# The order of two stages changed: decays of the second group ahead of the mixture, and the mixture's side jobs at other units

### What does this kernel compute?

```python
x = x + attn0(layernorm(x))     # stage 1: gated linear recurrence
x = x + ffn0(layernorm(x))      # stage 2: mixture of 8 experts, all of them computed
x = x + attn1(layernorm(x))     # stage 3: delta rule
x = x + ffn1(layernorm(x))      # stage 4: soft mixture

def attn0(x):
    gate, u = split(x @ Wi.T); u = causal_conv(u) + conv_b
    forget, inp = split(u @ Wg.T + bg)
    alpha = exp(-8 * softplus(forget_base) * sigmoid(forget))
    xt = sqrt(1 - alpha**2 + 1e-6) * sigmoid(inp) * u
    h = scan(h * alpha + xt)
    return (gelu(gate) * h) @ Wo.T

def ffn0(x):
    cw = softmax(x @ w_router) * softmax(x @ w_gating / 0.1); cw /= sum(cw)
    return sum_e cw[e] * ((silu(x @ w_gate[e]) * (x @ w_up[e])) @ w_down[e])

def attn1(x):    # its keys, queries, decays and first inverse start inside stage 2
    k = normalise(x @ Wk.T + bk); alpha, beta = sigmoid(x @ Wa.T + ba), sigmoid(x @ Wb.T + bb)
    ...
```

### Which lines change?

It changes the order of work and the buffers that this order needs; what is computed stays the same, but for the root of one norm, which moves from ScalarE to GpSimd. In stage 1, G's second convolution comes ahead of F's output product, three of G's four gate products instead of two are made, G's first two decays (tanh, exp) run on ScalarE and one square on VectorE before the barrier, and weight splits and copies of selectors move to other places and engines. In the mixture, the head has one gate product of G left and waits for G's tanh later; and the units of nearly all side jobs are other ones, with a unit between a producer and its consumer where there was none (turned slots: turn 24, copy 25; squares, sums and masks of stage 3's start at units of their own). Banks change where two jobs would now meet in one. The diff, cut to its core:

```diff
         self.nc.tensor.matmul(self.bank["decays"][:, 0:4], self.incl, self.la, start=True, stop=True)
         self.nc.tensor.matmul(self.bank["decays"][:, 4:8], self.below, self.la, start=True, stop=True).then_inc(self.s["dec_ps"], 1)
+
+    def sum_between(self, pe):
         pe.wait_ge(self.s["G"], 1)
         pe.wait_ge(self.s["qT"], 1)
         for t in range(TPI):
@@ -403,6 +405,9 @@
...
         v.tensor_tensor(self.kk, self.k, self.k, ALU.mult).then_inc(s["step"], 1)
+
+    def sum_squares(self, dve):
+        v, s = self.nc.vector, self.s
         dve.wait_ge(s["step"], 2)
...
-        dve.wait_ge(s["DT"], 1)
-        v.tensor_tensor(tile3(self.DT), tile3(self.DT), along(self.beta), ALU.mult).then_inc(s["step"], 1)
+
+    def weigh_between(self, dve):
+        dve.wait_ge(self.s["DT"], 1)
+        self.nc.vector.tensor_tensor(tile3(self.DT), tile3(self.DT), along(self.beta), ALU.mult).then_inc(self.s["step"], 1)
+
+    def mask_between(self, dve):
+        v, s = self.nc.vector, self.s
...
         F.proj, G.proj = (banks[0], banks[3]), (banks[7], banks[4])
-        F.fg_bank, G.fg_bank = (banks[3], banks[0], banks[1], banks[2]), (banks[7], banks[6], banks[5], banks[1])
+        F.fg_bank, G.fg_bank = (banks[3], banks[0], banks[1], banks[2]), (banks[7], banks[6], banks[1], banks[6])
         for B in groups:
...
                     p.memset(B.xT[:, :, 0:TAPS - 1], 0.0).then_inc(s["padz"], 1)
+                p.memset(left["exponent"][:, :], -0.5).then_inc(s["minus"], 1)
                 pool.wait_ge(wi_in, 16)
+                pool.wait_ge(s["xn"], 1)
                 for c in range(2):
                     pool.wait_ge(taps_in[c], 16)
                     of_half = taps[:, c * TAPS * HC:(c + 1) * TAPS * HC].rearrange("p (k h) -> p k h", k=TAPS)
                     p.tensor_tensor(of_half, of_half, wi[:, HID + c * HC:HID + (c + 1) * HC].unsqueeze(1).to_broadcast([P, TAPS, HC]), ALU.mult).then_inc(s["taps"], 1)
                 staging.low(pool, p, 0)
+                pool.wait_ge(F.s["y"], 2)
                 staging.low(pool, p, 1)
+                staging.low(pool, p, 2, [0, 1])
+                pool.wait_ge(s["minus"], 1)
+                next_norm.inverse_root(pool, nc, 0, left["exponent"][:, :])
 
...
                 load_set(0, ACT.Sqrt)
+                act.wait_ge(ident_in, 16)
+                a.copy(kept["ident16"][:, :], ident)
+                select(1)
                 norm.square_root(act, nc, 0)
...
-                load_set(6, ACT.Sqrt)
-                select(1)
+                load_set(6, ACT.Exp)
+                staging.high(act, a.copy, 3)
+                add_bias(G, 1)
                 select(2)
-                next_norm.square_root(act, nc, 0)
-                add_bias(G, 1)
-                load_set(7, ACT.Exp)
-                a.copy(kept["ident16"][:, :], ident)
+                for c in range(2):
+                    G.decay(act, nc, c, c)
 
...
                 convolve(G, 0)
                 project(G)
+                convolve(G, 1)
                 pe.wait_ge(F.s["tanh"], 4)
                 recurrence_out(pe, nc, F, wo, F.bank[2]).then_inc(s["out_ps"], 1)
-                convolve(G, 1)
                 pe.wait_ge(s["u"], 4)
                 pe.wait_ge(s["gelu"], 4)
-                for c in range(2):
+                for c in range(3):
                     forget_input(nc, G, c)
 
...
                 staging.high(dve, v.tensor_copy, 0)
-                staging.high(dve, v.tensor_copy, 1)
 
                 F.square(dve, nc, 0)
+                staging.high(dve, v.tensor_copy, 1, [0, 1])
                 F.square(dve, nc, 1)
                 F.gate_input(dve, nc, 0)
+                staging.high(dve, v.tensor_copy, 1, [2])
                 F.gate_input(dve, nc, 1)
                 staging.high(dve, v.tensor_copy, 2)
...
-                staging.high(dve, v.tensor_copy, 3)
 
                 xs = X[:, 0:STEP]
                 dve.wait_ge(s["out_ps"], 1)
                 v.tensor_tensor(xs, xs, F.bank[2][:, :], ALU.add).then_inc(s["xadd"], 1)
                 dve.wait_ge(s["xadd"], 1)
-                next_norm.variance(dve, nc, X, 0)
-                next_norm.invert(dve, nc, 0)
-                next_norm.apply(dve, nc, X, XN, 0).then_inc(s["xn_next"], 1)
+                next_norm.variance(dve, nc, X, 0, -1)
+                G.square(dve, nc, 0)
+                next_norm.shift_on_vector(dve, nc, X, XN, 0).then_inc(s["xn_next"], 1)
                 dve.wait_ge(s["xn_next"], 1)
...
-        TURN, COPY = (None, 24), (None, 25)
-        LOGITS, CENTRE, EXPS, WEIGHTS, ROWS = ((1, 25), (2, 26), (3, 27), (4, 28), (8, 32))
-        SPREAD = (range(9, 25, 2), range(33, 41))
-        SLOTS_MEAN, SLOTS_ROOT, SLOTS_NORM, TURN_SLOTS = 30, 32, 34, 41
-
-        OUT, ADD, ROOT, NORM = 7, 8, 10, 14
-        SPLIT = {LATE_EXPERTS[k] * 3 + n: m + n for k, m in enumerate((4, 8, 14, 19)) for n in range(3)}
+        TURN, COPY = (None, 20), (None, 21)
+        LOGITS, CENTRE, EXPS, WEIGHTS, ROWS = ((1, 22), (2, 23), (3, 24), (4, 25), (9, 30))
+        SPREAD = ((10, 11, 13, 17, 18, 23, 27, 29), range(31, 39))
+        SLOTS_MEAN, SLOTS_ROOT, SLOTS_NORM = (17, 19), (17, 19), (19, 26)
+        TURN_SLOTS, COPY_SLOTS, SCALE_SLOTS, SPLIT_SLOTS = (24, 27), (25, 28), (29, 30), (31, 33)
+
+        OUT, ADD, VARIANCE, ROOT, NORM = 7, 8, 13, 13, 15
+        SPLIT = {LATE_EXPERTS[k] * 3 + n: m + n for k, m in enumerate((4, 7, 12, 20)) for n in range(3)}
         B, this_norm, slot_norm, staging = left["group"], left["norm"], left["slot_norm"], left["staging"]
-        WEIGH = FC0 + LAG + 2
-
-        NEXT = UNITS + WEIGH + 2
+
+        WEIGH = {10 if e == 0 else FC0 * e + FC0 + LAG + 1: e for e in range(STEPS * E0 - 2)}
+        ACCUMULATE = {FC0 * e + FC0 + LAG + 1: e for e in range(1, STEPS * E0 - 2)}
+
+        TURN_OUT, ADD_OUT, ROOT_OUT, SHIFT_OUT, NEXT = 38, 39, 39, 41, 42
         later_loads = 16 * (1 + len(LATER))
...
                 def turn(i):
                     if i:
                         pe.wait_ge(s["xn"], i)
-                        pe.wait_ge(s["cwb"], E0)
+                        pe.wait_ge(s["cwT"], 1)
                     for t in range(TPI):
...
-                    pe.wait_ge(s["cwb"], STEPS * E0)
-                    pe.wait_ge(s["sen"], STEPS)
+                    pe.wait_ge(s["ctr"], STEPS)
+                    pe.wait_ge(s["sen"], half + 1)
                     if half:
...
                     for t in range(TPI):
-                        last = product(nc, banks[1][:, t * 2 * E0:(t + 1) * 2 * E0], cut(xT[i], slice(t * P, (t + 1) * P)), cut(wr2, slice(None)))
+                        last = product(nc, logits_bank[i][:, t * 2 * E0:(t + 1) * 2 * E0], cut(xT[i], slice(t * P, (t + 1) * P)), cut(wr2, slice(None)))
                     last.then_inc(s["lg_ps"], 1)
...
                         start.project_keys(pe)
                     if m == NEXT + 4:
                         start.project_queries(pe)
-                    if m == NEXT + 8:
+                    if m == NEXT + 9:
                         start.sum_decays(pe)
-                    if m == NEXT + 11:
+                    if m == NEXT + 10:
+                        start.sum_between(pe)
+                    if m == NEXT + 13:
                         start.turn_keys(pe)
-                    if m == NEXT + 12:
+                    if m == NEXT + 15:
                         start.products(pe)
-                    if m == NEXT + 14:
+                    if m == NEXT + 17:
                         start.turn_lower(pe)
 
                 turn(0)
-                forget_input(nc, B, 2)
+                pe.wait_ge(B.s["tanh"], 2)
+                forget_input(nc, B, 3)
                 gate(0)
-                forget_input(nc, B, 3)
                 for m in range(ALL):
-                    if m == 1:
-                        pe.wait_ge(B.s["tanh"], 4)
                     up(m)
                     if m + 1 < ALL:
...
-                B.decay(act, nc, 0, 0)
-                B.decay(act, nc, 1, 1)
...
-                nc.gpsimd.memset(exponent[:, :], -0.5).then_inc(s["minus"], 1)
-                for e in range(2, STAGES):
-                    staging.low(pool, nc.gpsimd, e)
-                pool.wait_ge(s["minus"], 1)
                 for m in range(ALL - 1):
                     low(m)
-                    e, k = divmod(m - WEIGH + 1, FC0)
-                    if e >= 0 and k == 0:
-                        accumulate(e)
+                    if m == 0:
+                        staging.low(pool, nc.gpsimd, 2, [2])
+                    elif m <= 3:
+                        staging.low(pool, nc.gpsimd, 3, [m - 1])
+                    if m in ACCUMULATE:
+                        accumulate(ACCUMULATE[m])
...
+                B.square(dve, nc, 1)
                 copy_turned(0)
-                B.square(dve, nc, 0)
-                B.square(dve, nc, 1)
+                v.memset(cwp[:, :], 0.0)
```

(94 more changed lines are left out.)

27 lines of the change are left out of this document (15 added, 12 removed).

### What did one profiled run look like?

How to read it: one execution, slowest core, us unless ns; L and a number is a source line. 1 busy time by engine, 2 the same in 40 slices (tenths; PEclk the granted TensorE clock), 3 DMA queues, 4 the chain that set the end, 5 groups by cost and what they waited for, 6 DMA issues and landing times. The chain is left out here.

```text
span 409.0 us, 6161 instructions; the slowest of 8 cores (403.1 to 409.0 us)
## 1 busy us (share of the span) xinstructions
PE 363.6 (89%) x2106; PEld 284.5 (70%) x2106; DVE 267.0 (65%) x619; ACT 220.4 (54%) x452; POOL 195.5 (48%) x230
## 2 busy tenths in 40 slices
PE   6998869899989889898799768997889998999983
PEld 2334357777768668676587766996767775999983
DVE  5597468896847635566676576555767877554645
ACT  3786668478647496797254421012347677544320
POOL 2260455486867575654584543401315666554400
PEclk9998989999999999999899968999899999899997
DMA  6896050000000000000000298000030000000001
GB/s 154 216 258 179 2 154 0 2 0 2 1 1 2 0 0 2 1 1 2 0 0 2 68 303 243 4 2 0 0 106 2 0 2 0 2 3 0 2 2 51
DMA packets 18926, 18.07 MB, mean 44 GB/s; under 512 B 2704, under 2 KB 15344, under 8 KB 18768
## 3 DMA queue, kind: packets, MB, share of 16 engines
q1 hardware_dynamic: 18752, 17.62, 15.5%
q10 hardware_dynamic: 144, 0.07, 0.1%
HBM read 17.15 MB, written 0.52 MB: 43 GB/s over the span
## 5 line engine op out<-in xcount | busy, mean ns | idle before, releaser
L1081 POOL TENSOR_TENSOR m_hT_low<-m_hs,m_hT_high 128x512 fp32r<-128x512 f32 x63 | 84.7, 1352 | 50.3 <-ACT m_hT_high L1007 50.0
L1216 DVE TENSOR_TENSOR m_hs<-m_hs,bank 128x512 f32<-128x512 f32 x64 | 43.6, 683 | 52.9 <-ACT m_hs L1001 32.6
L1007 ACT CAST m_hT_high<-m_hs 128x512 fp32r<-128x512 f32 x64 | 39.6, 618 | 19.6 <-DVE m_hs L1216 17.3
L1001 ACT ACTIVATE m_hs<-bank 128x512 f32<-128x512 f32 x64 | 38.4, 600 | 21.7 <-PE bank L134 21.4
L2014 ACT ACTIVATE second_work<-bank,kept_bg 128x256 f32<-128x256 f32 x32 | 13.4, 471 | 27.2 <-PE bank L134 27.2
L2269 DVE SCALAR_TENSOR_TENSOR second_work<-bank,kept_bu,second_work 128x256 f32<-128x256 f32 x32 | 14.0, 479 | 19.0 <-ACT second_work L2014 18.8
L936 PE MATMUL bank<-m_hT_high,down_high 128*128 128x512 f32 x64 | 25.5, 398 | 0.2 <-DVE m_hT_low L1284 0.2
L938 PE MATMUL bank<-m_hT_high,down_low 128*128 128x512 f32 x64 | 25.2, 394 | 0.0
L937 PE MATMUL bank<-m_hT_low,down_high 128*128 128x512 f32 x64 | 25.2, 394 | 0.0
L1089 POOL TENSOR_TENSOR stage<-stage,products 128x512 f32<-128x512 f32 x12 | 16.3, 1359 | 5.4 <-DVE products L1224 5.2
L132 PE MATMUL bank<-m_xT_high,up_high 128*128 128x512 f32 x32 | 15.4, 480 | 3.2 <-ACT spread L476 3.2
(11 more groups left out here) (540 smaller groups left out, 1121.5 us busy)
## 6 DMA issues: line engine op xcount, KB each, us to landing
stage<-in_w_gate_dram SPq DMA_DIRECT2D x8, 256.0 KB, 4.2
stage<-in_w_up_dram SPq DMA_DIRECT2D x8, 256.0 KB, 4.6
stage<-in_w_down_dram SPq DMA_DIRECT2D x8, 256.0 KB, 6.6
wg<-in_Wg_dram SPq DMA_DIRECT2D x1, 2048.0 KB, 11.2
wu<-in_Wu_dram SPq DMA_DIRECT2D x1, 2048.0 KB, 20.7
second_work<-in_bd_dram SPq DMA_DIRECT2D x1, 1024.0 KB, 4.8
const<-in_const_dram SPq DMA_DIRECT2D x1, 704.0 KB, 7.0
X<-in_x_dram SPq DMA_DIRECT2D x2, 256.0 KB, 4.8
```

Source lines behind the costliest of these rows:

```text
L1001: nc.scalar.activation(hs[m % DEPTH][:, :], gate_bank[m % 2][:, :], ACT.Silu).then_inc(s["silu"], 1)
L1007: nc.scalar.copy(hT[m % DEPTH][0][:, :], hu[m % DEPTH]).then_inc(s["hh"], 1)
L1081: nc.gpsimd.tensor_tensor(hT[m % DEPTH][1][:, :], hu[m % DEPTH], hT[m % DEPTH][0][:, :].bitcast(F32), ALU.subtract).then_inc(s["h"], 1)
L1216: v.tensor_tensor(hu[m % DEPTH], hs[m % DEPTH][:, :], up_bank[m % 2][:, :], ALU.mult).then_inc(s["hu"], 1)
```

### What were the times without the change?

| | us |
|---|---|
| median of 3 runs | 410.62 |
| lowest and highest | 409.35, 411.19 |
| the profiled execution: its own time | 410.51 |
| its span, first to last instruction, slowest core (4) | 409.0 |
| spans of the eight cores | 403.1 to 409.0 |
| busy in the span: PE | 363.6 (89%) |
| DVE | 267.0 (65%) |
| ACT | 220.4 (54%) |
| POOL | 195.5 (48%) |
| mean granted clock of the cores | 0.956 to 0.975 |

### What did the forecast say?

The prediction took TensorE to bound the kernel where the change acts, so its waits count: about 4.5 us from the seam and 5 from side jobs, 9.5 us, less 1 for the clock, gave 402.0 us, range 397.5 to 407.5.

### What happened to the run time?

Run time went down by 2.5%.

The kernel after took 399.59 and 400.17 us in its two undisturbed executions of six, against 408.51 to 411.26 us of the kernel before in the same rounds: a ratio of 0.975, with a 95% interval of 0.970 to 0.980.

What follows compares the result with a forecast made beforehand.

Steps and rivals of the forecast that it cites:

- That TensorE bounds the mixture and its waits are what counts: In the mixture TensorE has hardly any idle time, so its waits at the stage seam and side jobs set the time.
- The four waits that the prediction counted: TensorE's mixture waits for turned keys 2.6, turned slots 1.9, routing weights 1.8, second group's turned tokens 1.4: 7.7 us.
- 5 us of net gain from waits: Mixture side jobs: one more unit between producer and consumer hides two thirds of 7.7 us; the rest returns as small waits.
- The price of the clock: 1 us taken off the gain, since a TensorE with fewer rests may oftener see the granted clock of 0.87.
- The way to 415 us: Mixture behind its first units, 170 us, at clock 0.92 instead of near 1.00: costs some 14 us; slower by over 0.5%: 0.04.
- The seam of the two stages, 4.5 us: Between stage 1 and mixture: barrier about 1.0 us earlier, plus 3.0 to 3.5 us off behind it; about 4.5 us.
- The head, 3.0 to 3.5 us shorter: Behind the barrier, to the second unit's up product: decays and a square done earlier, G's later tanh no longer ahead.
- A unit between producer and consumer: At the mixture's side jobs, one more unit there should hide two thirds of 7.7 us of waits, about 5 us.
- The sum: Whole kernel: seam and side jobs give 9.5 us, less 1 us for the granted clock; forecast 402.0 us.

### Why was the prediction right in its time, and wrong in two steps that cancelled in part?

- **What made the kernel faster.** The new places of the mixture's side jobs. With them alone, and stage 1 and the mixture's head (up to its second unit) as before the change, the kernel took 400.02 and 401.56 us, as fast as with the whole change (399.59 and 400.17 us; before 408.51 to 411.26). The mixture behind its head then took 162.6 us instead of 173.7: TensorE was idle for 7.5 us less, and busy for 3.6 us less with the same matmuls. With the whole change it took 163.6 us, with 5.8 us less idle time and 4.3 us less busy time.
- **That TensorE bounds the mixture and its waits are what counts: right.** The four waits that the prediction counted, for the turned keys, the turned slots, the routing weights and the second group's tokens, 7.7 us, are gone; about 1 to 2 us came back as waits for the unit's own product on VectorE. It expected 5 us of net gain from waits and 5.8 us came, on the mean of the cores; with the side jobs' places alone it was 7.5 us.
- **The price of the clock: wrong in sign.** The prediction took 1 us off because a TensorE with fewer rests might be granted less, and read a granted clock of 0.87 in 13.5 us behind the mixture's first units as the clock of a full TensorE. That stretch begins right behind a wait of 3.2 us. Cut finer, on the same core, its clock is 0.50 to 0.53 until 60 us and 1.00 behind it, with TensorE full in both:

```profile
58.00:60.00 2.00, 2.00 (x9) 1.71 (x8) 1.81 (x3) 0.53 (x2) 0.88 (x1) 0.53 0.34 103
60.00:62.00 2.00, 2.00 (x14) 1.82 (x14) 0.28 (x2) 0.58 (x2) 1.28 (x1) 1.00 0.00 0
```

  The granted clock behind the mixture's head was 0.94 to 0.98 before and 0.99 to 1.00 after, and that is the 4.3 us. In the profile of before, the matmuls right behind the wait of 2.6 us took 0.63 us where they take 0.39 in the same stretch a little later: the clock fell at a rest, not under load. The Trainium skill, page "TensorE: Matmul & The Clock Gate", section "What's actually happening", has it so: the gate opens with activity and falls back to 1.2 GHz when the engine idles. By that rule fewer rests give clock back, and the trace agrees, with 0.39 against 0.63 us. The way to 415 us, a mixture at a clock of 0.92 because TensorE rests less, did not come about. Which rest costs clock is not settled: half clock followed the wait of 3.2 us on all eight cores of the kernel before and a wait of 1.1 us on six, but none followed a rest of 1.5 us that was put back on purpose.
- **The seam of the two stages, 4.5 us: wrong.** The barrier between the stages was expected 1 us earlier, and the mixture began 2.0 us later, at 47.8 us. The prediction followed only VectorE to the barrier. Before the change VectorE was not what held it (it stood idle for 5.3 us there, and TensorE was last); after it SyncE was last, which issues loads. The change put the low parts of expert 1's weights, which GpSimd makes, behind the gated output of the first group of tokens. SyncE's next load waited for that buffer until 39.4 us instead of 27, and 14 further loads at 0.43 us and more stood behind it, until 49.0 us, where VectorE was done at 45.2. With those loads issued ahead of the one that waits, TensorE's wait at the barrier fell from 4.7 to 0.8 us, the mixture began 3.5 us earlier, its head ran at full clock (4.3 us instead of 6.6) and one undisturbed execution took 393.47 us. With the seam's part of the change alone the kernel took 411.42 us, against 411.85 us before: nothing gained.
- **The head, 3.0 to 3.5 us shorter: met in part by luck.** It got 3.3 us shorter, from 9.9 to 6.6 us, but as a difference of two amounts that the prediction did not have. At full clock, as with the loads moved, it is 5.6 us shorter (4.3 us): 3.5 us of waits are gone, and TensorE is busy in it for 2.1 us less, mostly since one gate product moved out of it to the other side of the barrier. Behind the long wait at the barrier the head ran at a clock of 0.57 to 0.71, which took 2.3 us back.
- **A unit between producer and consumer, as the reason for the gain at the side jobs: incomplete.** For the largest wait, the turned keys, taking that unit away again brought back a wait of 0.2 us, and putting VectorE's weighing and masking of the decays back in one unit brought back no wait at the keys; both together brought back 1.5 us, where it had been 1.6 us on six cores and 2.6 us on two. So what was removed is a pair: a batch of 4.2 to 4.7 us on VectorE between two products of a unit that TensorE passes in 2.1 us, and a consumer with no room behind it. For the turned slots, the code has turn and copy one unit apart before as after (units 41 and 42, 43 and 44; then 24 and 25, 27 and 28); what moved is the distance to the product that waits for the second copy, from unit 44, the copy's own, to unit 42, 14 behind it. For the turned slots (1.9 us), the routing weights (1.8 us) and the second group's tokens (1.4 us) this was not tried one by one; that they have the same reason is argued, not shown.
- **The sum.** Expected 4.5 from the seam, 5 from the side jobs, less 1 for the clock: 8.5 us. Measured as the mean of the cores: 1.3 from the seam (3.3 less 2.0), 10.1 behind the head (5.8 of waits and 4.3 of clock), 0.5 lost behind the mixture: 10.9 us of span. That the forecast of 402 us is near 400 is luck in part: the seam's term was 3.2 us too large and the clock's 5.3 us too small.

### What carries over to other kernels?

- Before giving a barrier an earlier time, follow every queue to it, SyncE's too: a load that waits for a buffer holds up all loads behind it, and the barrier waits until the last is issued. Put loads that wait for nothing ahead of one that waits.
- In a loop of units, look for the engine that has side jobs longer than one unit of the bounding engine in a row; the wait often shows on another engine, behind a third. Split the batch or give the consumer room; here either alone was enough for the largest wait.
- A term for the granted clock needs a look at where the clock is low: if it is low behind rests, fewer rests give back time in the matmuls too.

### What did the runs show of the hardware?

VectorE's squares at the mixture's head, first of the kernel before (core 4), then of the kernel after (core 5):

```profile
49.12 3.43 DVE L488 TENSOR_TENSOR spread<-spread 96x512 f32<-96x512 f32 x2
```

```profile
49.48 0.69 DVE L498 TENSOR_TENSOR spread<-spread 96x512 f32<-96x512 f32 x1 [4.31 <-PEq L559]
```

The same VectorE product of 96x512 elements took 1.7 us in the mixture's head of the kernel before (two in 3.43 us), while GpSimd ran subtractions of 128x512 without a break, and 0.69 us in the kernel after, where GpSimd had nothing to do there. The Trainium skill, page "GPSIMD Engine Reference", section "1. Specifications", has GpSimd's interfaces to SBUF shared with VectorE, with contention when a VectorE instruction has two inputs there; the trace agrees, though no run tried it by itself. The same shows in the batch of decays, where no DMA was under way. VectorE's weighing of 128x512 decays took 1.79 us from 195.65 us in the kernel before, where this instruction of GpSimd ran beside it (core 4):

```profile
195.60 1.29 POOL L1081 TENSOR_TENSOR m_hT_low<-m_hs,m_hT_high 128x512 fp32r<-128x512 f32 x1
```

It took 0.68 us in the kernel with the batch and the products put back, where GpSimd's last one had just ended (core 2):

```profile
188.69 0.68 DVE L437 TENSOR_TENSOR spread<-spread,columns 128x512 f32<-128x512 f32 x1
```

VectorE's scale of 128x4 elements took 1.24 us in the batch where the product of 128x4 next to it took 0.15. It ended at 195.67 us, 0.03 us behind an instruction of GpSimd (from 193.91 to 195.64); in the kernel with both put back it took 1.25 us and ended at 188.71 us, where GpSimd ended at 188.68.
